# Rounding a quantised layer's weights one stage earlier, and reordering the experts stage

### What is the reference?

```python
for s in SHRINKS:                      # 16 values from 0.4 to 1.0
    scale = base * s
    deq = clip(round(wb / scale), -15, 15) * scale
    err = sum((deq - wb) ** 2)         # per block of 64; best_scale keeps the least
deq = clip(round(wb / best_scale), -15, 15) * best_scale
x = x + gate * squared_relu_ffn(x, deq)
```

### Which lines change?

The weights are loaded again, rounded and clipped in the last eight rounds of the latent stage, in pieces of 2048 columns, into int8 levels that lie in a buffer of the search. The rounds there take four slots of the search instead of three. The clip moves from GpSimd to two ReLUs on ScalarE. The quantised stage scales the levels in one VectorE operation. In the experts stage, gate and up of a chunk come first, the router after the first chunk, the weight four chunks later, the down products six steps later, and GpSimd begins with its low halves when the coefficients are there. Of the threshold's takes, 16 go from there and the finish to the graph attention stage, which had none.

```diff
+    def load_raw(self, sp, g):
+        if g == 0:
+            sp.wait_ge(self.summed, self.STEPS)
+        wait(sp, self.rounded, g - 1)
+        sp.dma_start(self.raw[g % 2], self.weights[:, g * 2 * self.GL:(g + 1) * 2 * self.GL]
+                     ).then_inc(self.raw_loaded[g % 2], 16)
+    def round_raw(self, dve, g):
+        nc, at = self.nc, slice(g * 2 * self.GB, (g + 1) * 2 * self.GB)
+        if g == 0:
+            self.chain.done(nc.vector.reciprocal(self.inverse[:], self.scales[:]))
+        dve.wait_ge(self.raw_loaded[g % 2], 16 * (g // 2 + 1))
+        wait(dve, self.lifted, g - 1)
+        nc.vector.tensor_tensor(self.blocks(self.loose[:, g % 2, :]), self.blocks(self.raw[g % 2]),
+                                self.inverse[:, at].unsqueeze(2).broadcast_to([P, 2 * self.GB, BLOCK]),
+                                ALU.mult).then_inc(self.rounded, 1)
+    def clip_levels(self, act, g):
+        nc = self.nc
+        act.wait_ge(self.rounded, g + 1)
+        wait(act, self.levelled, g)
+        nc.scalar.activation(self.lift, self.loose[:, g % 2, :], ACT.Relu, bias=QMAX).then_inc(self.lifted, 1)
+        act.wait_ge(self.lifted, g + 1)
+        nc.scalar.activation(self.levels[:, g, :], self.lift, ACT.Relu, scale=-1.0,
+                             bias=2.0 * QMAX).then_inc(self.levelled, 1)
...
# graph attention stage: rounds of VectorE
-                    rounds(l, ..., ((deep_vector, 0),) if l == 0 else ())
+                    rounds(l, ..., ((deep_vector, 0), (take, -1)) if l == 0 else ((take, 0),))
...
# latent stage
-        FIRST_SLOTS, ROUND_SLOTS = 4, (1, 2)
+        FIRST_SLOTS, ROUND_SLOTS = 4, (2, 2)
...
                     fill(slots)
+                late(s - (H + 3 - search.LEVELS))
...
# quantised stage
-                sp.dma_start(wt[:, 0, :], weight[:, 0:GL]).then_inc(loaded[0], 16)
-                for g in range(1, GROUPS):
-                    sp.dma_start(wt[:, g, :], weight[:, g * GL:(g + 1) * GL]).then_inc(loaded[g], 16)
...
-                    nc.gpsimd.tensor_scalar(clipped[:, g % RING, :], level[:, g % RING, :], QMAX, -QMAX,
-                                            ALU.min, ALU.max).then_inc(clipped_ready, 1)
-                    if g in POOL_SCALED:
-                        pool.wait_ge(clipped_ready, g + 1)
-                        scale(nc.gpsimd, g, scaled_p)
...
+                def scale(g):
+                    wait(dve, turned, (g - RING + 1) * QUADS)
+                    nc.vector.scalar_tensor_tensor(blocks(wt[:, g % RING, :]), blocks(search.levels[:, g, :]), QMAX,
+                                                   wide(negative[:, some(g)]), ALU.subtract,
+                                                   ALU.mult).then_inc(scaled, 1)
...
-                round_levels(0)
-                round_levels(1)
+                scale(0)
                 for g in range(GROUPS):
-                    if g not in POOL_SCALED:
-                        dve.wait_ge(clipped_ready, g + 1)
-                        scale(nc.vector, g, scaled_v)
-                    round_levels(g + 2)
+                    if g + 1 < GROUPS:
+                        scale(g + 1)
                     if g:
                         take_low(g - 1)
...
# experts stage
-    TAKES = 2
+    LAG, AHEAD, RING, SPLIT_FROM = 4, 3, 8, 3
...
-        split = split_of(st, CH)
+        split = split_of(st, CH - SPLIT_FROM)
...
-                for k in range(CH):
+                pool.wait_ge(coeff_ready, 1)
+                for k in range(CH - SPLIT_FROM):
                     split.pool_turn(pool, k)
...
+                def run(i, at):                  # TensorE, step i; at(f, k) runs f(k) if 0 <= k < CH
+                    at(gate_and_up, i)           # the router behind chunk 0
+                    at(weigh, i - LAG)
+                    at(put_out, i - LAG - AHEAD + 1)
...
+                    if k >= SPLIT_FROM:          # ScalarE, behind silu(k)
+                        split.act_turn(act, k - SPLIT_FROM)
...
+                def multiply(k):                 # VectorE
+                    dve.wait_ge(silu_ready, k + 1)
+                    wait(dve, hidden_ready, k - RING + 1)
+                    nc.vector.tensor_tensor(product[:, k % RING, :], act_out[:, k % 2, :], psum[:, UP + k % 2, 0:OWN],
+                                            ALU.mult).then_inc(multiplied, 1)
+                    if k == 0:
+                        shift_logits()
+                    if k == 1:
+                        find_coefficients()
+                    thresholds.take(dve, 1)
```

More of the change, by code:

```diff
@@ L226, in __init__ @@
         self.summed = st.sem("ss_summed")
+        self.raw_loaded = [st.sem(f"ss_raw_loaded{k}") for k in range(2)]
+        self.rounded = st.sem("ss_rounded")
+        self.lifted = st.sem("ss_lifted")
+        self.levelled = st.sem("ss_levelled")
+        flat = lambda tile: tile[:].rearrange("p a n -> p (a n)")
+        self.raw = (flat(self.wt), flat(self.unit))
+        self.loose = flat(self.below)[:, 0:4 * GL].bitcast(I8).rearrange("p (k n) -> p k n", k=2)
+        self.lift = flat(self.halves).bitcast(BF16)
+        self.levels = flat(self.error)[:, 0:4 * GL].bitcast(I8).rearrange("p (g n) -> p g n", n=2 * GL)
+        self.inverse = self.base
+        self.LEVELS = GROUPS // 2
     def use(self, *banks):
@@ L390, in dve_slot @@
             self.take_low(dve, g + 1)
-        if at == 12 and 1 <= g < self.GROUPS:
+        if at == 12 and 1 <= g <= self.GROUPS:
             self.choose(dve, g - 1)
+    def load_raw(self, sp, g):
[21 more added lines that the diff above has]
+                             bias=2.0 * QMAX).then_inc(self.levelled, 1)
     def choose(self, dve, g):
@@ L905, in _ @@
                         chain.done(nc.vector.tensor_scalar(last_stats[:, 2:3], last_stats[:, 1:2], -1.0, None, ALU.mult))
-                    rounds(l, lambda k: search.slots(search.dve_slot, dve, k), ((invert_and_copy, 0), (mask_scores, 1)), ((deep_vector, 0),) if l == 0 else ())
+                    rounds(l, lambda k: search.slots(search.dve_slot, dve, k), ((invert_and_copy, 0), (mask_scores, 1)),
+                           ((deep_vector, 0), (take, -1)) if l == 0 else ((take, 0),))
                     if l == 1:
@@ L1453, in latent_stage, with rounds @@
         SCORES, SHARED, PV, TURNED = 0, 2, 3, 4
-        FIRST_SLOTS, ROUND_SLOTS = 4, (1, 2)
+        FIRST_SLOTS, ROUND_SLOTS = 4, (2, 2)
         GROUP = 4
-        def rounds(fill, *halves):
+        def rounds(fill, late, *halves):
             for s in range(-3, H + 3):
@@ L1474, in _ @@
                 search.rest(search.sp_slot, sp)
+                for g in range(search.LEVELS):
+                    search.load_raw(sp, g)
             @block.gpsimd
@@ L1553, in put_out @@
                         last.then_inc(out_mm, 1)
-                rounds(lambda k: search.slots(search.pe_slot, pe, k),
+                rounds(lambda k: search.slots(search.pe_slot, pe, k), lambda g: None,
                        ((score, 1), (project_q, 3), (project_k, 2), (turn, 0)),
@@ L1588, in copy, with clip @@
                                          ACT.Copy).then_inc(copied_a, 1)
+                def clip(g):
+                    if g >= 1:
+                        search.clip_levels(act, g - 1)
                 def copy_lat(h):
@@ L1594, in copy_lat @@
                                          ACT.Copy).then_inc(lat_copied, 1)
-                rounds(lambda k: search.slots(search.act_slot, act, k),
+                rounds(lambda k: search.slots(search.act_slot, act, k), clip,
                        ((lambda h: copy_projection(h, 0), 3), (lambda h: copy_projection(h, 1), 2),
@@ L1600, in _ @@
                 search.rest(search.act_slot, act)
+                search.clip_levels(act, search.LEVELS - 1)
             @block.vector
@@ L1636, in copy, with round_raw @@
                                           psum[:, TURNED + 1, :]).then_inc(copied_v, 1)
+                def round_raw(g):
+                    if g >= 0:
+                        search.round_raw(dve, g)
                 def take(h):
@@ L1649, in add_out @@
                                                        ALU.mult, ALU.add).then_inc(x_ready, 1)
-                rounds(lambda k: search.slots(search.dve_slot, dve, k),
+                rounds(lambda k: search.slots(search.dve_slot, dve, k), round_raw,
                        ((maxima, 1), (copy, 0), (take, 0)), ((normalise, 1), (add_out, -2), (take, 0)))
@@ L1743, in quantised_stage @@
     BANKS_USED = 4
-    POOL_SCALED = (2, 4, 6)
     with Stage(nc) as st:
[L1746 to L1750, removed]
+        wt = st.sbuf("qw_w", [P, RING, GL])
+        negative = st.sbuf("qw_negative", [P, GROUPS * GB])
         own = st.sem("qw_own")
[L1752 to L1755, removed]
+        scaled = st.sem("qw_scaled")
         turned = st.sem("qw_turned")
@@ L1762, in quantised_stage @@
         some = lambda g: slice(g * GB, (g + 1) * GB)
```

(136 more changed lines are left out.)

57 lines of the change are left out of this document (11 added, 46 removed).

### Where does the old version spend its time?

One profiled execution on the slowest core, in us unless ns is written; L12 is line 12 of the kernel. 1 busy time (PEld: TensorE's weight loads), 2 busy tenths in 40 slices (PEclk: granted clock), 3 DMA queues, 4 the chain that ended last, 5 costly groups with the idle time before them and its releaser, 6 DMA issues. The chain is left out here.

```text
span 1355.3 us, 15661 instructions; the slowest of 8 cores (1339.1 to 1355.3 us)
## 1 busy us (share of the span) xinstructions
PE 931.6 (69%) x5224; PEld 461.7 (34%) x5224; DVE 930.0 (69%) x1504; ACT 637.0 (47%) x1225; POOL 435.8 (32%) x376
## 2 busy tenths in 40 slices
PE   2687778883554777758895678888345868467557
PEld 1233343431121222225422244345244633245225
DVE  4557644665985899888876577678597877449530
ACT  2667534653562666644973544343033338534122
POOL 2522111212550455525643312200171059435100
PEclk9678788885777888878997979999766979879769
DMA  6100000102431011138311000000420024233100
GB/s 209 48 0 10 22 0 1 32 24 93 153 127 55 24 32 32 33 104 284 110 32 55 0 16 1 0 1 0 158 90 1 1 81 148 65 122 102 43 9 16
DMA packets 25377, 79.14 MB, mean 58 GB/s; under 512 B 4401, under 2 KB 6066, under 8 KB 20818
## 3 DMA queue, kind: packets, MB, share of 16 engines
q1 hardware_dynamic: 18882, 67.38, 15.3%
q10 hardware_dynamic: 6416, 10.76, 3.1%
HBM read 69.20 MB, written 0.52 MB: 51 GB/s over the span
## 5 line engine op out<-in xcount | busy, mean ns | idle before, releaser
L277 POOL TENSOR_SCALAR ss_below<-ss_unit 128x1024 uint8<-128x1024 f32 x256 | 289.0, 1129 | 540.8 <-PE psum L303 462.5
L300 PE MATMUL psum<-ss_stack,ss_minus 128*64 128x512 f16 x1024 | 242.7, 433 | 155.9 <-ACT ss_error L347 129.2
L383 DVE TENSOR_REDUCE ss_errors<-ss_error 128x16 f32<-128x1024 f32 x256 | 298.9, 1212 | 42.3 <-ACT ss_error L347 37.7
L347 ACT ACTIVATE ss_error<-psum 128x512 f32<-128x512 f32 x512 | 273.4, 609 | 83.9 <-PE psum L303 52.5
L303 PE MATMUL psum<-ss_below,ss_add 128*64 128x512 fp8e4 x1024 | 239.4, 426 | 0.0
L300 PEld LDWEIGHTS psum<-ss_stack,ss_minus 128*64 128x64 f16 x1024 | 71.4, 118 | 315.3 <-issue 249.8
L303 PEld LDWEIGHTS psum<-ss_below,ss_add 128*64 128x64 bf16 x1024 | 74.7, 120 | 32.0 <-issue 19.3
L729 PE MATMUL psum<-gat_probs_t,gat_feat 128*64 128x512 f32 (+1 forms) x128 | 56.0, 592 | 13.8 <-ACT gat_sum_t L813 13.8
L1845 PE MATMUL psum<-ident,qw_w 128*128 128x128 f32 x128 | 27.3, 404 | 46.1 <-DVE qw_w L1767 19.5
L1792 POOL TENSOR_SCALAR qw_clipped<-qw_level 128x2048 bf16<-128x2048 int8 x8 | 21.0, 2628 | 108.7 <-DVE qw_level L1814 108.6
L1714 DVE MAX8 th_top<-th_work 128x8 f32<-128x512 f32 x80 | 54.8, 685 | 0.0
(11 more groups left out here) (422 smaller groups left out, 1898.1 us busy)
## 6 DMA issues: line engine op xcount, KB each, us to landing
ss_w<-in_w_quantised SPq DMA_DIRECT2D x16, 512.0 KB, 4.1
ss_stack<-ss_halves ACTq DMA_DIRECT2D x64, 128.0 KB, 2.7
bf_whole<-in_d_w SPq DMA_DIRECT2D x8, 1024.0 KB, 7.3
qw_w<-in_w_quantised SPq DMA_DIRECT2D x8, 1024.0 KB, 14.2
lw_wq<-in_Wq SPq DMA_DIRECT2D x4, 1024.0 KB, 8.3
out_weights<-in_Wo SPq DMA_DIRECT2D x4, 1024.0 KB, 6.9
s_whole<-in_W0g SPq DMA_DIRECT2D x4, 1024.0 KB, 5.9
s_whole<-in_W1g SPq DMA_DIRECT2D x16, 256.0 KB, 2.7
```

The source lines that it names most:

```text
L277: self.nc.gpsimd.tensor_scalar(self.below[:, n % self.RING, :], self.unit[:, g % self.UNITS, :], -1.0 / (FIRST + s), QMAX, ALU.mult, ALU.a ...
L300: nc.tensor.matmul(acc[half(row), :], self.minus[:], self.stack[:, g % self.UNITS, row, at], start=True, stop=False)
L347: self.nc.scalar.activation(self.error[:, n % self.ERRORS, k * 512:(k + 1) * 512], self.psum[:, self.bank_of[2 * n + k], :], ACT.Square, b ...
L383: nc.vector.tensor_reduce(self.errors[:, g % 2, :, s], self.blocks(self.error[:, n % self.ERRORS, :]), AX.X, ALU.add).then_inc(self.summed, 1)
```

### What were the times without the change?

| what | before |
|---|---|
| time, three runs | 1408.17 us median, 1361.17 to 1411.0 |
| profiled execution | 1357.05 us, span of its slowest core 1355.3 us |
| granted TensorE clock, mean | 0.833 |
| TensorE busy | 931.6 us (69%) |
| VectorE busy | 930.0 us (69%) |
| ScalarE busy | 637.0 us (47%) |
| GpSimd busy | 435.8 us (32%) |
| one take of the threshold on VectorE (80 of them) | 685 + 676 ns |
| first and last softmax maximum of the latent stage | 756.4 and 943.2 us |

### What was predicted before the run?

The prediction took VectorE to set the pace in the quantised stage and TensorE in the latent stage. Its terms, 28 + 18 - 6 - 5 = 35 us off 1361, gave 1326 us, range 1298 to 1374.

### Faster or slower?

Run time went down by 1.6%.

The kernel takes 1347.05 us, median of four timed runs (1338.79 to 1382.68), beside 1384.91 us of the kernel before (four runs, 1361.17 to 1411.0). Both spreads hold slow runs, in which the cores of one die show a lower granted clock; the ratio leaves them out and is 0.9843, 95% interval 0.9819 to 0.9866. By it the change saves some 21 us of 1361: it is faster, but by less than 2%. The profiled execution took 1338.79 us, its slowest core 1337.0 us.

The account below looks back on a forecast made before the run.

Parts of the forecast that it names:

- The quantised stage: Quantised stage: without load, roundings, clip and GpSimd's part, VectorE needs about 43 us instead of 71, a gain of 28 us.
- The latent stage: Late latent rounds: eight roundings of 2.29 us on VectorE mostly fit beside TensorE, with 6 us lost.
- The graph attention: Graph attention stage: the 16 takes moved there are some 22 us of VectorE work, with 5 us lost.
- The experts: Experts stage: hidden router and down products no longer in one end block; split started no earlier, some 18 us gained.
- Its rival for no gain: Latent and graph rounds paced by VectorE, experts still ring-bound: 35 us lost against 35, about 1360 us; within 2%, 0.29.

### Why the prediction came out too high in the gain

The forecast was 1326 us, 35 us below 1361. Measured was a ratio of 0.9843, some 21 us; the direction was right, the gain too large, and most of the chance stood on a gain over 2%.

**The quantised stage: right.** The forecast took 28 us off the stage, by counting what stays on VectorE: eight scalings of 2.29 us and eight times 2.47 us of low halves, with start and tail 43 us in place of 71. From VectorE's first instruction of the stage to the next norm it took 38.8 us in place of 69.7 (medians of the cores), 30.9 us less. A scaling took 2.28 us.

**The latent stage: the mechanism was there, and the size was small by some 3 us.** The forecast counted 6 us lost. It put the roundings beside TensorE, which sets the pace in the latent rounds, and they did fit there: up to its last addition to x that stretch grew by 1.4 us. The loss came behind it. The last two roundings stand behind that addition in VectorE's order and the last two clips behind them on ScalarE, so the quantised stage began 10.9 us after the addition's end (964.5 to 975.4), in the kernel before 3.6 us (961.9 to 965.5). Both hold on every core within 0.1 us. That makes 1.4 + 7.3 = 8.7 us. The two terms together are 28 - 6 = 22 us forecast and 30.9 - 8.7 = 22.2 us measured: each was some 3 us too small, and that their difference came out is luck.

**The graph attention: right, within 2 us.** The forecast was 5 us lost for the 16 takes of the threshold moved there; the stretch up to the first norm grew by 6.8 us, and with these takes left out alone that norm came back to 317.9 us from 322.2 to 324.7.

**The experts: here it failed.** The step was that the hidden router and the down products between the chunks still bring some 18 us although the split of the next weights "is started no earlier"; no sum of rows led to the 18. They brought nothing: the stage took 105.5 us before and 107.0 after, and with the old experts stage put back alone the kernel took 1336.0 us (ratio 0.9864 beside 0.9843). The forecast had the ring of two load buffers in hand, as 30 us of ScalarE's waits for loads, and treated it as a part of the loss rather than as the thread that the last products wait for. Its rival for no gain named the ring too, but only together with a VectorE that becomes the pace of the latent rounds; of the two the ring alone came true. The split is one chain of load, high half and low half over two buffers; it ended 88.0 us into the stage before and 87.5 us after, although it began 4.7 us earlier in it (24.7 in place of 29.4). Since its high halves stand in ScalarE's order between the silus and the high halves of the products, everything TensorE needs from ScalarE is tied to that chain, and the products that were begun earlier only waited longer: TensorE stood 14.64 us before its first weight. That this stand is a symptom and not the cause was shown by moving the awaited copy ahead of the split: the stand went from there to the next result of ScalarE, 14.65 us long, and the ratio was 0.9863. With eight buffers of 512 columns in place of two of 2048, in the same memory, the stage fell to 79.0 us and the kernel to 1311.7 us (ratio 0.9662). With those buffers and the old order the stage took 88.8 us. So the new order does have a worth, about 10 us of the stage; the ring hid it.

The stretch behind the split's end shows how. There the new order had 36 of the 72 matmuls of the down products left where the old one had 64 to 69, and yet the stage took another 19.5 us in place of 17.1. A stand of about 5 us, again a wait for ScalarE's results, came ahead of these 36, and on each core 18 to 27 of them then ran at the lower level of TensorE's clock, 0.63 us each in place of 0.38. With the eight buffers there was no such stand, none of the last 29 ran at the lower level, and they and the rest of the stage took 9.9 us. So what the moved products would have given was lost again to the stand and the clock behind it.

The Trainium skill states, in "PSUM — Partial Sum Buffer" under Engine vs sequencer instructions, that the queues of ScalarE, VectorE and GpSimd are strict FIFO. The traces agree: a copy of 0.36 us waited until 1194.77 behind two splits that waited 7.00 and 3.23 us for loads. The Trainium skill's "Perfetto Trace Analysis" says under Optimization Strategy that a gap that repeats on the engine that should be saturated can mean too few buffers for the next tile, by count or by size. Here the gap that repeated was ScalarE's wait for loads, 23.7 us in all with two buffers and 0.0 with eight smaller ones, and the stage went from 107.0 to 79.0 us: the runs agree in the number of buffers and their size taken together; neither was changed alone.

**The main cause of the measured outcome.** The kernel became 21 us faster because the rounding and the clip left the quantised stage: from the last addition of the latent stage to the next norm it took 49.7 us in place of 73.3, and the takes in the graph attention gave 5 to 7 us of that back. It did not become 35 us faster because the split of the last layer's weights, through a ring of two loads, holds up the end of the experts stage in either order: with eight smaller loads the stage fell by 28 us in the new order and by 17 in the old (105.8 to 88.8).

### What carries over to other kernels?

Before reordering a stage, follow every thread that must end in it, side work too, from its first to its last instruction: if one of them fills the stage, another order of the rest only moves the waits, and 14.64 us in one place become 14.65 in the next. Side work that waits for loads in the order of an engine that also serves the main chain ties the two together; with the same memory cut into more, smaller buffers it waited no more, and that was worth more than the whole reorder. Work moved into the last rounds of a stage should not stand behind that stage's last result: two roundings did, and the next stage began 7.3 us later for it.

### What did the runs show of the hardware?

At the end of the experts stage of the changed kernel TensorE stood 4.93 us, then its rows fill 1240 to 1257 without a gap, and the granted clock of that window is 0.55, near the lower of its two levels (1.2 GHz); in 1201 to 1234, with 30.16 of 33 us busy, it is 0.95, near the upper (2.4 GHz). A step of one weight and six down products took 3.82 us in that end (first down products of two steps at 1243.78 and 1247.60), and 2.03 us just ahead of the stand (weights at 1232.31 and 1234.34). The clock was low for the first 15 of these 17 us, 0.50 in 1240 to 1255, and then rose. With eight buffers of 512 columns in place of two of 2048 for the split there is no such stand, and the same end of the stage runs at a granted clock of 0.96 to 1.00 (1215 to 1237). So that stand cost more than its own length. It need not: in the kernel before, TensorE stood 8.84 us ahead of its down products (until 1259.71), and from 1262 to 1278 the granted clock was 0.96. Why the clock stayed low through 15 us of unbroken rows the runs don't show. The rows, first of the changed kernel, then of the one with the eight buffers, then of the kernel before:

```profile
1239.96 0.61 PE L2412 MATMUL psum<-down_high,moe_hidden_high 128*128 128x512 f16 x1 [4.93 <-DVE moe_hidden_low L2515]
1240.00:1255.00 15.00, 15.00 (x33) 4.99 (x34) 3.34 (x10) 1.67 (x4) 0.00 (x0) 0.50 0.00 1
```
```profile
1215.00:1222.00 7.00, 7.00 (x45) 4.06 (x42) 4.36 (x10) 4.74 (x11) 5.93 (x6) 1.00 0.28 88
1222.00:1230.00 8.00, 7.02 (x29) 2.82 (x29) 4.33 (x10) 2.35 (x6) 3.88 (x4) 1.00 0.00 1
1230.00:1237.00 7.00, 3.76 (x18) 1.48 (x16) 3.71 (x8) 1.69 (x2) 0.00 (x0) 0.96 0.00 0
```
```profile
1259.71 0.61 PE L159 MATMUL psum<-down_high,moe_hidden_high 128*128 128x512 f16 x1 [8.84 <-DVE moe_hidden_low L2438]
1262.00:1278.00 16.00, 15.16 (x68) 6.52 (x65) 7.53 (x16) 0.00 (x0) 0.61 (x1) 0.96 0.00 0
```
